# An RWKV-6 time mix with a quantised MLP on eight cores: six reorderings of instructions in a hand-ordered kernel

## The chip, the cores and the metric

The kernel runs on the eight cores of one Trainium2 chip. Every core computes two of the sixteen sequences and exchanges nothing with the others. The metric is the device time of the slowest core in microseconds (us), as the median of several executions. A profile of one execution on the slowest core goes with it. The engines are TensorE (PE, with its weight loads as PEld), VectorE (DVE), ScalarE (ACT), GpSimd (POOL) and SyncE (SP), which issues most of the transfers. Each engine has a queue of its own and works it off in order; semaphores hold an instruction until what it needs is there.

## The reference

Cut to what matters, with `x` of shape (16, 512, 256), sixteen heads of sixteen channels, and an MLP of width 1024:

```python
xn = layernorm(x)
# time mix
xx = shift(xn) - xn
m = tanh((xn + xx * maa_x) @ maa_w1)             # five ranks of 32
xw, xk, xv, xr, xg = (xn + xx * (maa_f + m_f @ maa_w2[f]) for f in "wkvrg")
r, k, v = xr @ W_r, xk @ W_k, xv @ W_v
g = silu(xg @ W_g)
wdec = exp(-exp(time_decay + tanh(xw @ decay_w1) @ decay_w2))
for t in range(T):                               # a state of 16 x 16 for each head
    kv = k[t, :, None] * v[t, None, :]
    y[t] = r[t] @ (S + faaaa[:, None] * kv)
    S = S * wdec[t][:, None] + kv
yn = (y - mean(y)) / sqrt(var(y) + GN_EPS)       # for each head
mix = (yn * gn_gamma + gn_beta) * g @ W_o
# MLP, with weights from integers and scales
h = layernorm(xn) * ln_gamma + ln_beta
z = silu(h @ fc1 + fc1_bias) @ fc2 + fc2_bias
out = x + mix + (xn + 0.5 * z)
```

`x + xn` is the residual that the kernel builds from `x` ahead of the two sums.

## The kernel before, in words

A core's 1024 tokens are four units of 256 tokens (`UNITS`), two for each sequence. The recurrence is done in blocks of eight tokens (`STEP`): within a block by pairs of tokens (`levels`, `scores`, `inside_first`, `inside_last`), over blocks by a scan of DVE on the state (`rises`, `even_rises`, `scan`), whose result is multiplied with the receptances in four groups (`times_r`, L1328, into `z_buf`) and summed over the state's rows by PE (`sum_y`, L636, into `y_ps`). PE's products go to a ring of seven banks in PSUM (`ring`). A table made by `tiles()` gives each tile its place in the ring, and so says which tile has to be read before a bank is written again (`bank_free`). ACT reads most tiles, and DVE those in `BY_VECTOR`.

The order of every engine is written out by hand. The loop `for s in range(1, UNITS - 1)` runs twice, for s = 1 and s = 2; each round works on three units at once. For unit s it turns keys and values (`keys_by_token`, `values_by_token`, L578 and L591), makes the states and their sums, and the MLP's first half (`mlp_in`, `mlp_silu`). For the next unit n = s + 1 it makes mixes, projections, decays and `levels`. For the unit before, q = s - 1, it finishes the group norm: variance on PE (`group_var`), its reciprocal on DVE (`inverse`, L1341 and L1344), the root on ACT (`deviation`, L971, for which a table is loaded), the root spread and turned by PE (`group_rstd`, L658), norm and gate on DVE (`group_norm` L1369, `gate` L1377), the output products on PE (`output`), and the sum on DVE. That sum starts from a residual that ACT makes from x (`residual` of ACT, L1003), to which DVE adds the MLP's bias (`residual` of DVE, L1174; for unit 0 also the early half of the MLP, L1181) and then the output tiles (`add_out`, L1188), after which SP stores it (`store`). `split_z` (L1152) makes the low half of the normalised MLP input, after ACT has made it (`z`, L860).

After the loop stands the tail for unit 3. There PE does the MLP's products of both token tiles (`final_start`, `mlp_products`, L665), then adds the mix's products (`mix_products`, L673) as soon as DVE has normalised the tile (`norm_last`, L1360 and L1362). In the loop of DVE the end of a round reads:

```python
                for g in range(GROUPS):
                    times_r(s, g)
                scale_mix(n, G_)
                group_norm(q)
                gate(q)
                ...
                levels(n)
                y_out(s)
                residual(q)
                add_out(q)
                split_z(n)
```

`scale_mix(n, G_)` (L1205) multiplies the gate's mix, which POOL then completes with an accumulating transfer (L442). `y_out` (L1337) adds the sums to y. At the start of the next round `inside_first` (L1262 to L1274) reads the banks of the scores; L1266 frees the bank that the mixes of PE (L512) need.

Of the kernel before, what the change touches and what calls it, by code (L numbers as in the profile page):

```python
# [11 lines left out]
ACT = mybir.ActivationFunctionType  # L12
# [49 lines left out]
def tiles():  # L62

    def of(u, *names):
        return [(name, u) for name in names]

    last = UNITS - 1
    order = of(0, "xn", "w1", *MIXES, "v") + of(1, "xn") + of(0, "td", "mg", "dw", "k", "r")
    order += of(1, "w1") + of(0, "g") + of(1, *MIXES) + of(2, "xn") + of(0, *SCORES, "kt", "vt", "z")
    order += of(1, "v", "td") + of(0, *RISES) + of(1, "k", "mg", "dw", "r")  # L70
    order += of(0, FCS[0]) + of(1, "g") + of(0, *FCS[1:3]) + of(2, "w1") + of(0, FCS[3]) + of(1, "z") + of(0, EARLY[0]) + of(1, *SCORES)
    for s in range(1, last):
        n, q = s + 1, s - 1
        order += of(s, "kt", "vt") + of(n, *MIXES) + of(s, FCS[0], *RISES, FCS[1]) + of(q, "var") + of(s, FCS[2])
        if n < last:
            order += of(n + 1, "xn")
        order += of(s, FCS[3])
        if q == 0:
            order += of(q, EARLY[1])
        order += of(n, "v", "td", "k") + of(q, "rstd") + of(n, "mg", "dw", "r") + of(q, *OUTS) + of(n, "g", "z")  # L80
        if n < last:
            order += of(n + 1, "w1")
        order += of(n, *SCORES)
    s, q = last, last - 1
    order += of(s, "kt", "vt", FCS[0]) + of(q, "var") + of(s, *RISES, *FCS[1:]) + of(q, "rstd")
    return order + of(q, *OUTS) + of(s, "var", "rstd")
# [23 lines left out]
def time_mix_and_mlp(nc, x, vectors, time_maa_w1, time_maa_w2, decay_w1, decay_w2, w_proj, w_o,  # L110
                     fc1_q, fc1_s, fc2_q, fc2_s, fc2_b, out):
    ctx = ExitStack()
    with ctx:
# [229 lines left out]
        def _(sp):  # L343
# [28 lines left out]
                sp.dma_start(sc1, spread(fc1_s.rearrange("a n -> (a n)"))).then_inc(fc1_loaded, 16)  # L372

            def store(u):
                drained(sp, OUTS[-1], u)
                sp.dma_start(out_v[:, u * TT:(u + 1) * TT], resid[u % 2][:, :, :]).then_inc(out_stored[u % 2], 16)

            def store_final(t):
# [87 lines left out]
        def _(pe):  # L466
# [192 lines left out]
                                               rstd_wide[:, t * CT:(t + 1) * CT].rearrange("p a j h -> p (a j h)"), ident[:])  # L659
                last.then_inc(tile_filled, 1)  # L660

            def mlp_products(out, q, t, alone=False):

                for f in range(FT):
                    last = nc.tensor.matmul(out, y1[q % 2][:, f, t * P:(t + 1) * P], fc2_sb[:, f], start=(f == 0),  # L665
                                            stop=(alone and f == FT - 1))
                return last
# [31 lines left out]
                output_mlp(q, t)  # L699
                output_mix(q, t)  # L700

            def final_start(t):

                u = UNITS - 1
                bank_free(pe, len(AT) + t)
                drained(pe, FCS[-1], u)
                mlp_products(final_ps[t][:, 0:C], u, t)

            def keep_clock(out, count):

# [41 lines left out]
            z_turn(1)  # L752
            early_mlp(0)
            scores(1)
            sum_y(0, 2)
            for s in range(1, UNITS - 1):
                n, q = s + 1, s - 1
                keys_by_token(s)
                values_by_token(s)
                if s == 1:  # L760
                    sum_y(q, GROUPS - 1)
                mixes(n)
                mlp_in(s, 0)
                rises(s)
                mlp_in(s, 2)
                group_var(q)
                mlp_in(s, 4)
                if n + 1 < UNITS:
                    xn_turn(n + 1)
                mlp_in(s, 6)  # L770
                if q == 0:
                    early_mlp(1)
                project(n, V_, "v")
                decay_rank(n)
                sum_y(s, 0)
                project(n, K_, "k")
                group_rstd(q)
                decay_out(n)
                sum_y(s, 1)
                project(n, R_, "r")  # L780
                sum_y(s, 2)
                output(q, 0)
                sum_y(s, 3)
                output(q, 1)
                project(n, G_, "g")
                z_turn(n)
                if n + 1 < UNITS:
                    rank(n + 1)
                scores(n)
# [18 lines left out]
            sum_y(u, 3)  # L808
            final_start(0)
            group_var(u)  # L810
            final_start(1)
            group_rstd(u)
            for t in range(TT):
                mix_products(final_ps[t][:, 0:C], u, t).then_inc(final_filled, 1)

# [1 line left out]
        def _(act):  # L817
# [239 lines left out]
            for s in range(1, UNITS - 1):  # L1057
                n, q = s + 1, s - 1
                keys_by_token(s)
                values_by_token(s)  # L1060
                for f in MIX_ORDER[:-1]:
                    mix(n, f)
                if s == 1:
                    squares(q)
                mlp_silu(s, 0)
                odd_rises(s)
                grows(s)
                mlp_silu(s, 2)
                mlp_silu(s, 4)
                if n + 1 < UNITS:  # L1070
                    xn(n + 1)
                mlp_silu(s, 6)
                if q == 0:
                    early_mlp(1)
                values(n)
                deviation(q)
                decay_rank(n)
                keys(n)
                mix(n, G_)
                decays(n)  # L1080
                receptances(n)
                if n + 2 < UNITS:
                    normalise(n + 2)
                second_norm(n)
                residual(q)
                gates(n)
                squares(s)
                z(n)
                if n + 1 < UNITS:
                    rank(n + 1)  # L1090
# [18 lines left out]
        def _(dve):  # L1109
# [59 lines left out]
            def residual(u):  # L1169
                dve.wait_ge(resid_part, u + 1)  # L1170
                if u == 0:
                    dve.wait_ge(tail_ready, 1)
                r = resid[u % 2][:, :, :]
                b2_in = tt(r, r, b2_sb[:, :].unsqueeze(1).to_broadcast([P, TT, C]), ALU.add)  # L1174
                if u > 0:
# [5 lines left out]
                    tt(r, r, early_sb[:, :, :], ALU.add).then_inc(resid_ready, 1)  # L1181

            def add_out(q):
                dve.wait_ge(resid_ready, q + 1)
                for t in range(TT):
                    dve.wait_ge(tile_filled, after(OUTS[t], q))
                    r = resid[q % 2][:, t]
                    nc.vector.scalar_tensor_tensor(r, bank(OUTS[t], q)[:, 0:C], 0.5, r, ALU.mult, ALU.add  # L1188
                                                   ).then_inc(dve_drained, 1)
# [190 lines left out]

            def final_out(t):
                u = UNITS - 1
                dve.wait_ge(resid_ready, u + 1)
                dve.wait_ge(final_filled, t + 1)  # L1384
                r = resid[u % 2][:, t]
                nc.vector.scalar_tensor_tensor(r, final_ps[t][:, 0:C], 0.5, r, ALU.mult, ALU.add  # L1386
# [61 lines left out]
            for s in range(1, UNITS - 1):  # L1448
# [9 lines left out]
                scan(s)  # L1458
                for g in range(GROUPS):
                    times_r(s, g)  # L1460
                scale_mix(n, G_)
                group_norm(q)
                gate(q)
                carry_over(s + 1)
                if n + 1 < UNITS:
                    shift(n + 1)
                    mix_rank(n + 1)
                levels(n)
                y_out(s)
                residual(q)  # L1470
                add_out(q)
                split_z(n)
            u = UNITS - 1
            q = u - 1
            inside_first(u)
# [9 lines left out]
            times_r(u, 3)  # L1485
            y_out(u, slice(0, CT // 2))
            y_out(u, slice(CT // 2, CT))
            residual(q)
            residual(u)
            gate_last(u)  # L1490
            add_out(q)
            inverse(u)
            for t in range(TT):
                norm_last(u, t)
            for t in range(TT):
# [47 lines left out]
```

## Time and profile before

| what | value |
|---|---|
| median of 3 runs | 184.89 us (184.71 to 184.89) |
| the profiled execution | 184.85 us |
| its span on the slowest core | 183.1 us |
| spans of the eight cores | 181.9 to 183.1 us |
| PE busy | 164.2 us, 90% |
| weight loads (PEld) busy | 124.7 us, 68% |
| DVE busy | 153.4 us, 84% |
| ACT busy | 114.3 us, 62% |
| POOL busy | 34.7 us, 19% |

The span is the time from the first to the last instruction on a core; the execution's own time has 1.75 us more around it. Busy shares are averages over stretches in which different engines are full, so they don't say which one sets the time at a given place. A group of rows names the engine, the line of the kernel, the output and the inputs by the program's names without buffer numbers.

### The profile page before, as it was taken

The page shows a single profiled execution, that of the slowest core. Times are in us where ns is not written, and L with a number is a line of the kernel's source. Part 1 is how long each engine was busy: PE and PEld are TensorE (multiplying, and loading weights), DVE is VectorE, ACT ScalarE, POOL GpSimd, SP SyncE. Part 2 cuts the span into 40 slices and gives each one's busy share as a digit, 9 for nine tenths or more (in the row PEclk, how much of TensorE's full clock was granted, in tenths as well). Part 3 has the DMA queues.
Part 4 walks back from the last instruction along what each step waited for, and adds up shares of the span by engine and source line. Part 5 has one row for each costly group of instructions (what it writes and reads, how often), then busy time and mean ns, then how long its engine had stood idle before and what let it go on. Part 6 is the DMA issues. An engine that isn't in the chain of part 4 may idle for free. (4 is left out here: it accounts for less than half of the span.)

```text
span 183.1 us, 4032 instructions; the slowest of 8 cores (181.9 to 183.1 us)
## 1 busy us (share of the span) xinstructions
PE 164.2 (90%) x1602; PEld 124.7 (68%) x1602; DVE 153.4 (84%) x263; ACT 114.3 (62%) x231; POOL 34.7 (19%) x67
## 2 busy tenths in 40 slices
PE   7669898789898967999999688999999999999974
PEld 6447685567786825898666457966778789675962
DVE  2397999999999999999969989999993299994723
ACT  3318589999974807982987479869810879900100
POOL 2639695050000000370020003700200000000000
PEclk9997999999999999999999999999999999999999
DMA  4799991052000000095004010950300100000101
GB/s 100 224 278 284 308 326 48 3 82 38 4 0 0 0 4 0 4 147 86 0 0 63 0 59 4 148 84 0 57 1 9 52 4 4 0 0 0 47 16 57
DMA packets 9523, 11.62 MB, mean 63 GB/s; under 512 B 960, under 2 KB 8992, under 8 KB 9248
## 3 DMA queue, kind: packets, MB, share of 16 engines
q1 hardware_dynamic: 6240, 8.21, 15.3%
q0 software_dynamic: 3264, 3.15, 12.0%
q8 instruction: 13, 0.21, 0.4%
q14 instruction: 6, 0.05, 0.1%
HBM read 7.16 MB, written 1.05 MB: 45 GB/s over the span
## 5 line engine op out<-in xcount | busy, mean ns | idle before, releaser
L1328 DVE TENSOR_TENSOR z_buf<-start,rk 128x2048 f32<-128x2048 f32 x16 | 35.9, 2286 | 0.1
L442 POOL DMA_DIRECT2D mixed<-xnT x12 | 14.9, 1766 | 85.3 <-DVE mixed L1205 85.3
L665 PE MATMUL ring<-fc_sb,y 128*128 128x256 f32 x128 | 29.5, 383 | 0.6 <-ACT y L989 0.6
L665 PEld LDWEIGHTS ring<-fc_sb,y 128*128 128x128 f32 x128 | 23.7, 190 | 5.3 <-issue 1.2
L472 PE MATMUL ring<-hT_hi,fc_hi 128*128 128x256 f32 x64 | 19.4, 304 | 0.0
L636 PE MATMUL y_ps<-z_buf,gather 128*32 128x256 f32 x256 | 17.1, 385 | 2.1 <-DVE z_buf L1328 2.1
L472 PE MATMUL ring<-hT_lo,fc_hi 128*128 128x256 f32 x64 | 18.0, 282 | 0.0
L472 PE MATMUL ring<-hT_hi,fc_lo 128*128 128x256 f32 x64 | 18.0, 281 | 0.0
L874 ACT ACTIVATE mixed<-ring,vec 128x256 f32<-128x256 f32 x40 | 15.7, 496 | 3.7 <-PE ring L512 2.5
L989 ACT ACTIVATE y<-ring,vec 128x256 f32<-128x256 f32 x32 | 13.7, 502 | 5.1 <-PE ring L472 5.0
L1205 DVE TENSOR_TENSOR mixed<-mixed,xx 128x512 f32<-128x512 f32 x20 | 13.1, 685 | 3.0 <-ACT mixed L874 3.0
L636 PEld LDWEIGHTS y_ps<-z_buf,gather 128*32 128x32 f32 x256 | 6.7, 109 | 10.4 <-DVE z_buf L1328 4.2
L472 PEld LDWEIGHTS ring<-hT_hi,fc_hi 128*128 128x128 f32 x64 | 12.1, 188 | 2.2 <-issue 1.7
L472 PEld LDWEIGHTS ring<-hT_lo,fc_hi 128*128 128x128 f32 x64 | 12.1, 189 | 0.1
L472 PEld LDWEIGHTS ring<-hT_hi,fc_lo 128*128 128x128 f32 x64 | 12.0, 188 | 0.0
L567 PE MATMUL ring<-e,head_ones 128*64 128x256 f32 (+2 forms) x64 | 9.1, 415 | 2.9 <-DVE resid L1188 1.7
L712 PE MATMUL y_ps<-early_sb 128*128 128x256 f32 x26 | 9.8, 545 | 1.2 <-DVE early_sb L1389 1.2
L930 ACT ACTIVATE vx<-ring,here 128x512 f32<-128x512 f32 x16 | 9.8, 709 | 0.9 <-PE ring L591 0.9
L1318 DVE TENSOR_TENSOR_SCAN start<-grow,start 128x1056 f32<-128x1056 f32 x4 | 9.3, 2326 | 0.2
L673 PE MATMUL ring<-wo_sb,y_sb 128*128 128x256 f32 x32 | 8.5, 392 | 1.0 <-DVE y_sb L1362 1.0
L712 PEld LDWEIGHTS y_ps<-early_sb 128*128 128x128 f32 x26 | 7.1, 286 | 3.3 <-DVE early_sb L1389 1.2
L953 ACT ACTIVATE g_sb<-ring 128x512 f32<-128x512 f32 x4 | 2.4, 598 | 10.9 <-PE ring L472 10.9
(150 smaller groups left out, 360.3 us busy)
## 6 DMA issues: line engine op xcount, KB each, us to landing
mixed<-xnT POOLq DMA_DIRECT2D x12, 256.0 KB, 5.1
y<-fc_q SPq DMA_DIRECT2D x1, 1024.0 KB, 11.5
y<-fc_s SPq DMA_DIRECT2D x1, 1024.0 KB, 15.5
fc_sb<-fc_q SPq DMA_DIRECT2D x1, 1024.0 KB, 14.9
sc<-fc_s SPq DMA_DIRECT2D x1, 1024.0 KB, 14.6
out<-resid SPq DMA_DIRECT2D x3, 256.0 KB, 2.4
x_sb<-x SPq DMA_DIRECT2D x2, 256.0 KB, 4.3
x_sb<-x SPq DMA_DIRECT2D x1, 512.0 KB, 10.1
```

The costliest lines, as they stand in the source:

```text
L442: nc.gpsimd.dma_start(mixed[f][:, :, :], xnT[:, :, tok(n, 1)], accum_op=ALU.add).then_inc(mix_added[f], 16)
L472: last = nc.tensor.matmul(ring[0:rows, AT[name, u] % RING, part], w, m, start=start, stop=stop)
L567: last = nc.tensor.matmul(ring[rows, AT[name, n] % RING, at:at + width], head_ones[:], e[:, a], start=True, stop=True)
L636: last = nc.tensor.matmul(y_ps[rows, g // 2], gather[:, k], z[:, i * 2 + lo, a], start=(k == 0), stop=(k == STRIPES - 1))
L665: last = nc.tensor.matmul(out, y1[q % 2][:, f, t * P:(t + 1) * P], fc2_sb[:, f], start=(f == 0), stop=(alone and f == FT - 1))
L712: nc.tensor.matmul(out, idle[:, 0:P], idle[:, :], start=True, stop=True)
L874: last = activation(mixed[f][:, a], pair(TILE_OF[f], n)[:, a], ACT.Identity, bias=vec[:, k:k + 1])
L930: last = activation(vx[:, i].rearrange("p t c -> p (t c)"), bank("vt", u), ACT.Copy, scale=here[:, i:i + 1])
L989: last = activation(y1[u % 2][:, f + k], pair(f"fc{f}", u)[:, k], ACT.Silu, bias=vec[:, FC1B + f + k:FC1B + f + k + 1])
L1205: tt(m, m, xx[n % 2][:, :, :], ALU.mult).then_inc(mix_scaled, 1)
L1318: nc.vector.tensor_tensor_scan(s, grow[:, :, :].rearrange("p l i -> p (l i)"), s, 0.0, ALU.mult, ALU.add).then_inc(scan_done, 1)
L1328: tt(z_of(u, g)[:, :, :, :], start[:, g * lanes:(g + 1) * lanes, 0:BLOCKS].unsqueeze(3).to_broadcast([P, lanes, BLOCKS, STEP]), rk[u % 2][ ...
```

## The change

It moves work in six places and adds one activation of a single element; nothing else is computed.

- Keys and values of unit 1 are turned on PE ahead of the third and fourth state sums of unit 0 instead of between them. The order of the tiles in the ring stays what it was.
- DVE does the group norm and gate of unit q ahead of the scaling of the next unit's gate mix.
- ACT makes the root of unit q (`deviation`) right behind the MLP's last activation of the round, ahead of the early MLP half and the values of the next unit. An activation of one element with the tanh follows it, so that the table for the tanh is loaded there.
- DVE adds the outputs to the residual, splits z, and only then adds the bias. The store waits for the bias (`resid_ready`) instead of the outputs, and the outputs wait for ACT's part of the residual (`resid_part`).
- In the tail DVE adds the bias of unit 2 behind the reciprocal of unit 3.
- In the tail PE turns unit 3's root behind the fifth of the eight products of the second token tile, and not behind the eighth.

The order on DVE in the round of unit 1, from the state products to the levels, before (the gate's mix is `mixed`, `y_sb` the output of the state, `start` the state at the blocks' starts):

```order
L1318 SCALAR_TENSOR_TENSOR start<-grow,start 128x1056
L1328 TENSOR_TENSOR z_buf<-start,rk 128x2048 x4
L1205 TENSOR_TENSOR mixed<-mixed,xx 128x512
L1369 SCALAR_TENSOR_TENSOR y_sb<-y_sb,vec,ring 128x256 x2
L1377 SCALAR_TENSOR_TENSOR y_sb<-y_sb,vec,g_sb 128x256 x2
```

and of the change:

```order
L1326 SCALAR_TENSOR_TENSOR start<-grow,start 128x1056
L1336 TENSOR_TENSOR z_buf<-start,rk 128x2048 x4
L1377 SCALAR_TENSOR_TENSOR y_sb<-y_sb,vec,ring 128x256 x2
L1385 SCALAR_TENSOR_TENSOR y_sb<-y_sb,vec,g_sb 128x256 x2
L1213 TENSOR_TENSOR mixed<-mixed,xx 128x512
```

The scaling has gone behind norm and gate, directly ahead of the shift that needs it.

The end of that round on DVE, before (`resid` is the residual, `b_sb` the bias, `early_sb` the early half of the MLP, `p` the products of the scores):

```order
L1337 TENSOR_TENSOR y_sb<-y_sb,y_ps 128x512
L1174 TENSOR_TENSOR resid<-resid,b_sb 128x512
L1181 TENSOR_TENSOR resid<-resid,early_sb 128x512
L1188 SCALAR_TENSOR_TENSOR resid<-ring,resid 128x256 x2
L1152 TENSOR_TENSOR hT_lo<-hT,hT_hi 128x512
L1262 TENSOR_TENSOR y_sb<-ring,v_sb 128x512
L1263 TENSOR_TENSOR p<-ring,v_sb 128x256
L1266 TENSOR_TENSOR p<-ring,v_sb 128x512
```

and of the change:

```order
L1345 TENSOR_TENSOR y_sb<-y_sb,y_ps 128x512
L1196 SCALAR_TENSOR_TENSOR resid<-ring,resid 128x256 x2
L1158 TENSOR_TENSOR hT_lo<-hT,hT_hi 128x512
L1182 TENSOR_TENSOR resid<-resid,b_sb 128x512
L1189 TENSOR_TENSOR resid<-resid,early_sb 128x512
L1270 TENSOR_TENSOR y_sb<-ring,v_sb 128x512
L1271 TENSOR_TENSOR p<-ring,v_sb 128x256
L1274 TENSOR_TENSOR p<-ring,v_sb 128x512
```

The outputs' sums have come up behind y's, and the two adds to the residual stand between the split and the first product of the scores.

The tail of PE before (`fc_sb` and `y_1` are the MLP's second product, `y_sq` the squares, `wo_sb` the output weight):

```order
L665 MATMUL ring<-fc_sb,y_1 128x256 x8
L649 MATMUL ring<-head_mean,y_sq 128x16 x4
L665 MATMUL ring<-fc_sb,y_1 128x256 x8
L658 MATMUL ring<-ident,rstd_wide 128x128 x2
L673 MATMUL ring<-wo_sb,y_sb 128x256 x4
```

and of the change:

```order
L669 MATMUL ring<-fc_sb,y_1 128x256 x8
L651 MATMUL ring<-head_mean,y_sq 128x16 x4
L669 MATMUL ring<-fc_sb,y_1 128x256 x5
L660 MATMUL ring<-ident,rstd_wide 128x128 x2
L669 MATMUL ring<-fc_sb,y_1 128x256 x3
L677 MATMUL ring<-wo_sb,y_sb 128x256 x4
```

The two transposes of the root have moved up by three products.

The diff, with the table of the ring's order left out:

```diff
             def store(u):
-                drained(sp, OUTS[-1], u)
+                sp.wait_ge(resid_ready, u + 1 + (u == UNITS - 2))
...
-            def mlp_products(out, q, t, alone=False):
+            def mlp_products(out, q, t, meanwhile=None, alone=False):
                 for f in range(FT):
+                    if meanwhile and f == FT * 5 // 8:
+                        meanwhile()
...
             scores(1)
+            keys_by_token(1)
+            values_by_token(1)
             sum_y(0, 2)
+            sum_y(0, GROUPS - 1)
             for s in range(1, UNITS - 1):
                 n, q = s + 1, s - 1
-                keys_by_token(s)
-                values_by_token(s)
-                if s == 1:
-                    sum_y(q, GROUPS - 1)
+                if s > 1:
+                    keys_by_token(s)
+                    values_by_token(s)
...
-            final_start(1)
-            group_rstd(u)
+            final_start(1, meanwhile=lambda: group_rstd(u))
...
                 mlp_silu(s, 6)
+                deviation(q)
+                activation(warm[:], one[:, 0:1], ACT.Tanh)
                 if q == 0:
                     early_mlp(1)
                 values(n)
-                deviation(q)
                 decay_rank(n)
...
             def residual(u):
                 dve.wait_ge(resid_part, u + 1)
...
+                if u < UNITS - 1:
+                    drained(dve, OUTS[-1], u)
...
             def add_out(q):
-                dve.wait_ge(resid_ready, q + 1)
+                dve.wait_ge(resid_part, q + 1)
...
             def final_out(t):
                 u = UNITS - 1
-                dve.wait_ge(resid_ready, u + 1)
+                dve.wait_ge(resid_ready, u)
...
-                scale_mix(n, G_)
                 group_norm(q)
                 gate(q)
+                scale_mix(n, G_)
...
                 y_out(s)
-                residual(q)
                 add_out(q)
                 split_z(n)
+                residual(q)
...
-            residual(q)
             residual(u)
             gate_last(u)
             add_out(q)
             inverse(u)
+            residual(q)
```

## Rows read from the trace of the kernel before

**Rows 1.** Windows: stretch, its length, busy us of each engine (instructions), clock, DMA.

```profile
56.00:92.00 36.00, 32.62 (x376) 25.39 (x370) 35.21 (x50) 22.73 (x48) 4.90 (x4) 1.00 0.21 30
...
107.00:129.00 22.00, 20.75 (x284) 16.55 (x282) 21.62 (x30) 18.94 (x39) 4.90 (x4) 1.00 0.37 57
129.00:146.00 17.00, 17.00 (x115) 12.72 (x114) 10.22 (x22) 7.38 (x13) 1.20 (x1) 1.00 0.16 32
```

**Rows 2.** The chain that ended last: start, us, engine, tile and line.

```profile
155.88 4.50 DVE z_buf L1328 x2
...
160.43 1.07 PE y_ps L636 x16
...
173.52 3.55 PE ring L665 x16
177.07 0.23 PE ring L658 x2
...
178.33 2.01 PE ring L673 x8
```

**Rows 3.** Timeline around 71: start, us, engine, instruction, [idle before, and who ended it].

```profile
71.53 1.15 PE L512 MATMUL ring<-m_sb,w_sb 32*128 32x256 f32 x16 [0.97 <-DVE p L1266]
```

**Rows 4.** Timeline, 82 to 98: the round of unit 1.

```profile
82.73 8.94 DVE L1328 TENSOR_TENSOR z_buf<-start,rk 128x2048 f32<-128x2048 f32 x4
...
91.06 0.38 PE L658 MATMUL ring<-ident,rstd_wide 128*128 128x128 f32 x2
...
93.44 0.69 DVE L1205 TENSOR_TENSOR mixed<-mixed,xx 128x512 f32<-128x512 f32 x1 [1.77 <-ACT mixed L874]
...
95.49 0.60 ACT L915 ACTIVATE rk<-ring 128x512 f32<-128x512 f32 x1 [0.70 <-PE ring L472]
95.78 0.66 DVE L1145 TENSOR_TENSOR xx<-xnT 128x512 f32<-128x512 f32 x1
...
97.28 0.68 DVE L1220 TENSOR_TENSOR e<-e,rk 128x512 f32<-128x512 f32 x1
```

**Rows 5.** Timeline, 103 to 115: that round's end and the next one's start.

```profile
103.01 0.68 DVE L1337 TENSOR_TENSOR y_sb<-y_sb,y_ps 128x512 f32<-128x512 f32 x1
...
105.06 0.76 DVE L1188 SCALAR_TENSOR_TENSOR resid<-ring,resid 128x256 f32<-128x256 f32 x2
...
105.53 1.08 PE L567 MATMUL ring<-e,head_ones 128*64 128x512 f32 x4 [1.69 <-DVE resid L1188]
...
106.27 0.69 DVE L1152 TENSOR_TENSOR hT_lo<-hT,hT_hi 128x512 fp32r<-128x512 f32 x1 [0.46 <-ACT hT_hi L860]
...
106.88 0.68 DVE L1262 TENSOR_TENSOR y_sb<-ring,v_sb 128x512 f32<-128x512 f32 x1
...
108.64 1.15 PE L512 MATMUL ring<-m_sb,w_sb 32*128 32x256 f32 x16 [0.55 <-DVE p L1266]
...
114.64 2.16 DVE L1309 SCALAR_TENSOR_TENSOR start<-ring,parity,start 128x128 f32<-128x128 f32 x8 [0.21 <-ACT start L946]
```

**Rows 6.** Timeline, 119 to 146: the round of unit 2.

```profile
119.48 0.84 ACT L989 ACTIVATE y<-ring,vec 128x256 f32<-128x256 f32 x2 [0.60 <-PE ring L472]
...
122.11 0.59 PEld L636 LDWEIGHTS y_ps<-z_buf,gather 128*32 128x32 f32 x16 [0.38 <-DVE z_buf L1328]
...
123.55 1.28 ACT L879 ACT_TABLE_LOAD   x1
...
124.85 0.38 ACT L879 ACTIVATE tdh<-ring 128x256 f32<-128x256 f32 x1
...
125.28 0.18 PEld L538 LDWEIGHTS ring<-tdh,w2g_sb 64*128 64x128 f32 x1 [0.19 <-ACT tdh L879]
...
145.11 0.69 DVE L1152 TENSOR_TENSOR hT_lo<-hT,hT_hi 128x512 fp32r<-128x512 f32 x1 [4.28 <-ACT hT_hi L860]
```

**Rows 7.** Timeline, 174 to 175: the last root.

```profile
174.24 0.42 ACT L971 ACTIVATE rstd_wide<-var_inv 128x256 f32<-128x256 f32 x1 [3.67 <-DVE var_inv L1344]
```

More of the change, by code:

```diff
@@ L70, in tiles @@
     order += of(1, "v", "td") + of(0, *RISES) + of(1, "k", "mg", "dw", "r")
-    order += of(0, FCS[0]) + of(1, "g") + of(0, *FCS[1:3]) + of(2, "w1") + of(0, FCS[3]) + of(1, "z") + of(0, EARLY[0]) + of(1, *SCORES)
+    order += of(0, FCS[0]) + of(1, "g") + of(0, *FCS[1:3]) + of(2, "w1") + of(0, FCS[3]) + of(1, "z") + of(0, EARLY[0]) + of(1, *SCORES) + of(1, "kt", "vt")
     for s in range(1, last):
         n, q = s + 1, s - 1
-        order += of(s, "kt", "vt") + of(n, *MIXES) + of(s, FCS[0], *RISES, FCS[1]) + of(q, "var") + of(s, FCS[2])
+        if s > 1:
+            order += of(s, "kt", "vt")
+        order += of(n, *MIXES) + of(s, FCS[0], *RISES, FCS[1]) + of(q, "var") + of(s, FCS[2])
         if n < last:
@@ L700, in output, with final_start @@
                 output_mix(q, t)
-            def final_start(t):
+            def final_start(t, meanwhile=None):
                 u = UNITS - 1
@@ L706, in final_start @@
                 drained(pe, FCS[-1], u)
-                mlp_products(final_ps[t][:, 0:C], u, t)
+                mlp_products(final_ps[t][:, 0:C], u, t, meanwhile)
             def keep_clock(out, count):
@@ L754, in _ @@
             scores(1)
+            keys_by_token(1)
+            values_by_token(1)
             sum_y(0, 2)
+            sum_y(0, GROUPS - 1)
             for s in range(1, UNITS - 1):
                 n, q = s + 1, s - 1
-                keys_by_token(s)
-                values_by_token(s)
-                if s == 1:
-                    sum_y(q, GROUPS - 1)
+                if s > 1:
+                    keys_by_token(s)
+                    values_by_token(s)
                 mixes(n)
```

## The prediction

> **What bounds the kernel now.** I read the windows first, then the chain that ended last, then the timeline at each place that the change touches. Times are us from the start of the span. In the windows [rows 1] the reader is to see that VectorE (DVE) is the full engine while the units' states are made: 35.21 of 36 us from 56 to 92, and 21.62 of 22 from 107 to 129. From 129 to 146 it has 10.22 of 17, and TensorE (PE) is full with 17.00. So a wait of PE that is removed in the first two stretches is worth nothing unless DVE comes sooner as well, and in the third one it is the other way about. The chain [rows 2] shows the end: DVE's second product of state and receptance for the last unit is done at 155.88 + 4.50 = 160.38, PE starts its sum at 160.43, and from there PE runs without a hole to 177.30, waits 1.03 us for the normalised tile, and does the last products from 178.33. The end thus moves with two things only: when DVE delivers at 160.38, and that hole of 1.03 us.
>
> **Turned keys and values of unit 1 ahead of a state sum: 0.** PE's next work after them, the mixes of unit 2, starts at 71.53 after a wait of 0.97 us for DVE's L1266, which frees a bank of the scores [rows 3]. That read stands in a queue of DVE that has no hole [rows 1], and nothing in that queue waits for the turned keys, the values or the sum. PE will wait more just before 71.53 and less earlier. ScalarE (ACT) copies the keys sooner, but its next work needs the mixes. The cover is DVE's queue; without it, up to the 0.97 us would come back.
>
> **Unit 1's round: group norm and gate ahead of the gate's mix.** DVE ends its four state products at 82.73 + 8.94 = 91.67 and then waits 1.77 us, to 93.44, for ACT's mix of the gate [rows 4]. The root's tile leaves PE at 91.06 + 0.38 = 91.44, so norm and gate can start at 91.67. They take what lies between 93.44 and 95.78 less 0.60 for the scaling, 1.74 us, and end at 93.4, so the scaling starts at 93.44 as before. What follows it comes 1.74 us sooner, L1145 at 94.04, and the levels at L1220, which stand 97.28 - 95.78 = 1.50 us behind, could start at 95.54. They also need ACT's copy of the receptances, done at 95.49 + 0.60 = 96.09. PE loses a wait of 0.19 us on the tanh ahead of it, seen at the same place of the next round [rows 6], so the copy ends at about 95.90 and the levels start at 95.95: 1.33 us sooner instead of 1.74.
>
> **The same round's end: outputs and split ahead of the bias.** y's add moves from 103.01 to 101.68 [rows 5]. The split of z (L1152) starts 106.27 - 103.01 = 3.26 us behind it, because ACT squares y and makes z in between. So the split starts at 104.94, while DVE has finished the outputs at about 103.0: a new hole of 1.9 us. Only then come the two adds to the residual. They cost 105.06 - 103.01 - 0.60 = 1.45 us and used to lie in front of the outputs, where ACT's work covered all but 0.46 us. Behind the split nothing covers them: 104.94 + 0.61 + 1.45 = 107.0 for unit 2's first score product (L1262), against 106.88, where 0.61 is the step from the split to it. I take 0.05 us late, as part of the 1.45 is the wait of an add for the one before it. The whole 1.33 us is given back. PE's wait of 1.69 us at 105.53 (a bank that the outputs free) goes, and comes back at once in front of the mixes, which start at 108.64 after a wait for L1266 again. That read stands where it stood. PE's own queue was ready some 2 us sooner, and that moves nothing but ACT's copies and a DVE wait of 0.21 us at 114.64, which I count as gone because ACT's mixes now start when PE's end.
>
> **Unit 2's round: PE sets the pace.** PE's sum waited at 122.11 for DVE's first product [rows 6], so it gains what DVE gains, 0.21 - 0.05 = 0.16 us. The 0.19 us wait at 125.28 for the tanh goes too, since ACT now makes the root before the values. PE is then full until its gate product, and ACT's z and DVE's split follow from that, so the split at 145.11 comes 0.35 us sooner. Norm ahead of scaling brings nothing here, as the scaling did not wait. The one add to the residual used to lie inside DVE's wait of 4.28 us; now it stands between the split and the last unit's first product. It costs 0.61 us (the step of that split, same shape) to 0.72 us (half of the 1.45): I take 0.65. DVE's path to 160.38 is therefore 0.65 - 0.35 = **0.30 us longer**. Ends: 0.1 and 0.75, the latter if neither small wait of PE gives anything.
>
> **ACT's new order.** The added one-element tanh and the earlier root come ahead of the values of the next unit. In unit 2's round ACT is free for them at 119.48 + 0.84 = 120.32 at the latest. Load, root, load, tanh, copy of the values and the tanh of the decay are 1.28 + 0.42 + 1.28 + 0.2 + 0.60 + 0.38 = 4.16 us, each from such a row [rows 6, 7, 4], the one-element tanh being put at about half the root's 0.42. They end by 124.5, and PE needs the last at 125.28 - 0.35 = 124.9, so at least 0.4 us are to spare. In the row the load at 123.55 takes 1.28 us and the tanh starts at 124.85, right behind it. The Trainium skill (ScalarE: Activation LUTs, What ACT_TABLE_LOAD costs) puts a switch at about 2.66 us, as the load is followed by a drain; by it ACT would need 2.76 us more for the two switches, and the sum would be that of the second rival below. The trace disagrees: no drain stands behind this load.
>
> **The tail: the last root amid the products.** ACT has the root at 174.24 + 0.42 = 174.66 [rows 7], and PE reaches the place behind five of the eight products at 173.52 + 5/8 x 3.55 = 175.74 [rows 2], so the transpose need not wait. The tile then becomes a normalised one 178.33 - 177.07 = 1.26 us later, at 177.0, and PE is busy with the three products left until 177.30. The hole of **1.03 us** goes whole, and everything behind follows. The residual of unit 2, now behind the last reciprocal, lies in DVE's wait for the root, and its store goes out behind it, still ahead of the last stores: nothing. Ends: 0.9, if half of the transposes' 0.23 us becomes a hole between the products, and 1.03.
>
> **Sum.** +0.30 - 1.03 = -0.73 us. The profiled execution took 184.85 us, 0.04 under the median of 184.89, so **184.1 us**. About 0.2%, 0.37 us, is what a measurement here can tell from no change. The likeliest case's own range is 183.7 to 184.5.
>
> **Rivals.**
> 1. *Slower: the adds behind the split are not paid for.* Place: DVE, unit 1's round. The forecast pays for 1.33 us of adds with 1.33 us of norm and gate done in DVE's wait, and the margin of that is 91.67 - 91.44 = 0.23 us. If the levels gain only g, everything of DVE up to 160.38 is 1.33 - g later: -0.73 + 1.33 - g. With g = 0 it is 185.45, and slower from g below 0.23. For it: the thin margin. Against: PE's transpose waits for nothing on DVE. 8%.
> 2. *Slower: the switches of ACT are longer than the row says.* Beyond the 0.4 us to spare PE's decay products wait, and DVE's end with them; with 2.76 us more they are up to 2.4 us late, up to 186.5. Against: both loads of the trace are 1.28 us with nothing behind. 3%. That is the page's rule named above.
> 3. *PE's waits count in full.* 1.69 + 0.97 + 0.19 + 1.03 = 3.9 us, 181.0. Against: the wait on L1266, behind a full DVE. 4%.
> 4. *The tail's root comes no sooner*, because PE waits there or the norm is late: 184.85 + 0.30 = 185.15, no change. It needs the root at 175.74 + 1.03 = 176.8, 2.1 us later than it was. 5%.
> 5. *The adds cost their full price and PE's small waits give nothing*: 0.75 - 0.9 = -0.15, 184.7, no change. 12%.
> 6. *More reaches the end*: the add of unit 2 is hidden after all (0.65, 183.45), and PE, whose queue is ready 2 us sooner in unit 1's round, passes on as much again as the 0.35 counted: 183.1 to 183.5. 10%.
>
> The forecast has the other 58%, of which 5 lie within 0.2%. So faster 53 + 4 + 10 = 67%, same 5 + 5 + 12 = 22%, slower 11%. The range 183.0 to 184.9 leaves out rivals 1 to 4, 20%.
>
> **What would show it.** Right: the group norm of unit 0 starts at about 91.7; the split of unit 2 has a wait of nearly 2 us on ACT's z; PE waits about 2.7 us for L1266 ahead of unit 2's mixes; the last unit's first score product comes about 0.3 us later than 145.72 (0.61 behind 145.11); the last products start where the MLP's end. Wrong: mixes well ahead of 108.6, a last product of states ahead of 160.4, a hole left ahead of the last products, or a decay product that waits for ACT's tanh.

## The result and the profile after

The changed kernel took **185.75 and 186.09 us**, the kernel before 184.81 us as median of 4 (184.71 to 184.89): a ratio of 1.0061, interval 1.0036 to 1.0085. It is 0.6% slower, where the prediction had 184.1 us and 0.4% faster. Some executions, of the kernel before too, had two to eight cores at a mean granted clock of 0.82 to 0.86; such executions are left out, and where too few are left (keep_clock, adds_first, norm_tail and tail_only) spans of single cores with a whole clock are compared.

The page of the changed kernel, slice by slice of 4.6 us (TensorE's busy tenths, then the clock granted to it in tenths):

```profile
PE   7669896979898967999999859999999979999993
...
PEclk9999999999999999999999966999999996999999
```

The clock row has 6 in the slices from about 106 to 115 us and again at about 152. Before, the clock was 1.00 in every stretch of [rows 1]. By cores (span, mean clock), where the one with the lowest clock is the slowest:

```profile
core 0: 183.9 us, clock 0.972
core 1: 181.7 us, clock 0.991
...
core 6: 182.5 us, clock 0.981
core 7: 181.9 us, clock 0.991
```

Windows of TensorE around the end of unit 1's round (stretch, length, busy us, instructions, clock, DMA share, GB/s), on two cores (of core 0 also the piece from 108 to 111):

```profile
core 0: us, PE busy (x), PEclk, DMA share, GB/s
104.00:120.00 16.00, 13.35 (x208) 0.79 0.49 81
...
108.00:111.00 3.00, 3.00 (x22) 0.50 0.00 0
...
core 1: us, PE busy (x), PEclk, DMA share, GB/s
104.00:120.00 16.00, 13.30 (x222) 1.00 0.44 73
```

And the timeline of TensorE there, core 0 first, then core 1 (start, us, instruction, [idle before, and who ended it]):

```profile
107.64 2.09 PE L514 MATMUL ring<-m_sb,w_sb 32*128 32x256 f32 x16 [2.65 <-DVE p L1274]
...
150.17 2.20 PE L610 MATMUL ring<-vx,kt_sb 32*32 32x128 f32 x128 [1.00 <-ACT y L994]
```

```profile
108.46 1.15 PE L514 MATMUL ring<-m_sb,w_sb 32*128 32x256 f32 x16 [2.65 <-DVE p L1274]
```

Both cores stand still for the same 2.65 us ahead of unit 3's mixes (the prediction calls them unit 2's; in the round of s = 2 they are those of n = 3). On core 1 the mixes then take 1.15 us, as in [rows 5]; on core 0 they take 2.09, that is at 1.2 instead of 2.4 GHz. Ahead of L610, the products of values and keys (`rises`), both wait again, 1.00 and 0.97 us, and about 1.3 us after L610 starts core 0 falls a second time. Behind the first fall the product of the states follows late, and VectorE, which core 1 shows at 114.17 without a wait, waits on core 0:

```profile
115.32 2.16 DVE L1317 SCALAR_TENSOR_TENSOR start<-ring,parity,start 128x128 f32<-128x128 f32 x8 [1.85 <-ACT start L951]
```

Core 0's whole program is 0.84 us ahead of core 1's at unit 1's state products (81.55 against 82.39), so 115.32 is 1.99 us late. At the last unit's state products (157.35 against 155.80) it is 2.39 late, and at the end of its span 3.0 us (183.9 + 0.84 - 181.7).

In this execution five of the eight cores lose clock after the first 20 us: cores 3 and 4 between 60 and 80 us (0.91 in that stretch), cores 0, 5 and 6 between 104 and 120, and cores 0 and 6 once more between 146 and 160. Not all fall at once: on core 6 the mixes start at 107.62 behind a wait of 2.66 us and still take 1.15, and the clock is down from about 108.9. Cores 1, 2 and 7 lost some only in the first 20 us (0.91), as cores of the kernel before do too. A mean clock of 0.991 can thus stand for one short fall or for such a start.

The Trainium skill (TensorE: Matmul & The Clock Gate, What's actually happening) says that "the default state is throttled, and activity releases the throttle". The rows agree in that the clock is at 0.50, which is 1.2 GHz, directly behind a standstill on core 0, though only some cores fall.

**Core 1, whose clock is whole from 60 to 165 us, shows the steps of the prediction.** VectorE:

```profile
91.24 0.86 DVE L1377 SCALAR_TENSOR_TENSOR y_sb<-y_sb,vec,ring 128x256 f32<-128x256 f32 x2
...
95.76 0.69 DVE L1228 TENSOR_TENSOR e<-e,rk 128x512 f32<-128x512 f32 x1 [0.47 <-ACT rk L920]
...
104.77 0.69 DVE L1158 TENSOR_TENSOR hT_lo<-hT,hT_hi 128x512 fp32r<-128x512 f32 x1 [1.91 <-ACT hT_hi L865]
...
106.70 0.68 DVE L1270 TENSOR_TENSOR y_sb<-ring,v_sb 128x512 f32<-128x512 f32 x1
...
114.17 2.15 DVE L1317 SCALAR_TENSOR_TENSOR start<-ring,parity,start 128x128 f32<-128x128 f32 x8
...
144.43 0.69 DVE L1158 TENSOR_TENSOR hT_lo<-hT,hT_hi 128x512 fp32r<-128x512 f32 x1 [4.27 <-ACT hT_hi L865]
```

ScalarE, in the round of unit 2:

```profile
119.49 1.28 ACT L976 ACT_TABLE_LOAD   x1
120.79 0.42 ACT L976 ACTIVATE rstd_wide<-var_inv 128x256 f32<-128x256 f32 x1
121.22 1.28 ACT L1079 ACT_TABLE_LOAD   x1
122.51 0.20 ACT L1079 ACTIVATE warm<-one 128x1 f32<-128x1 f32 x1
...
123.10 0.38 ACT L884 ACTIVATE tdh<-ring 128x256 f32<-128x256 f32 x1
```

And the chain that ended last:

```profile
160.35 1.07 PE y_ps L638 x16
...
173.44 2.25 PE ring L669 x10
175.70 0.22 PE ring L660 x2
175.92 1.30 PE ring L669 x6
177.21 1.75 PE ring L677 x8
```

This core's state products of unit 1 start at 82.39 where [rows 4] have 82.73, so 0.34 us is added before its times are set beside those of before.

- Levels (L1228): 95.76 + 0.34 = 96.10 against 97.28, 1.18 us sooner (predicted 1.33).
- The hole on VectorE ahead of the split (L1158): 1.91 us (1.9).
- Unit 2's first score product (L1270): 107.04 against 106.88, 0.16 late (0.05).
- The wait of 0.21 us at L1317 is gone, as predicted, and the split of the last unit is 0.34 us sooner than at 145.11 (0.35).
- The last unit's sum (L638): 160.69 against 160.43, 0.26 late (0.30).
- The last products: 177.55 against 178.33. Less the 0.26, the tail's hole gave 1.04 us (1.03). The products themselves take 1.75 instead of 2.01.
- ScalarE's two switches take 1.28 us each with the next activation right behind, and its tanh ends at 123.48; TensorE's product with it starts at 124.61 on this core. The Trainium skill's 2.66 us for a switch (ScalarE: Activation LUTs, What ACT_TABLE_LOAD costs) is not seen here either, and the second rival is out.

Together 0.26 - 1.04 - 0.26 = -1.04 us. So with the clock whole the change is worth more than the -0.73 of the sum, and the loss lies wholly in the clock.

### The profile page after: what moved, and what is told of

It is laid out like the page before. It is cut to its first block, busy times and chain, and to the rows that moved or that the text cites. A ratio compares the mean times of both kernels' runs of the same rounds, so it can differ in the third digit from the quotient of the medians.

```text
span 183.9 us, 4036 instructions; the slowest of 8 cores (181.7 to 183.9 us)
## 1 busy us (share of the span) xinstructions
PE 165.3 (90%) x1602; PEld 126.6 (69%) x1602; DVE 153.5 (83%) x263; ACT 114.8 (62%) x233; POOL 34.3 (19%) x67
## 4 chain that ended last, share of the span: by engine, by line
PE 55%; DVE 15%; issue 3%; ACT 2%; DVEq 0%; ACTq 0%
PE ring L474 19%; PE ring L669 14%; PE y_ps L638 6%; DVE z_buf L1336 5%; PE ring L677 4%; PE ring L610 3%; PE ring L514 2%; PE ring L651 1%; DVE start L1326 1%; DVE fc_sb L1173 1%; PE ring L569 1%; PE ring L540 1%; PE ring L527 1%; ACT vx L935 1%; PE ring L490 1%
## 5 line engine op out<-in xcount | busy, mean ns | idle before, releaser
L474 PE MATMUL ring<-hT_hi,fc_hi 128*128 128x256 f32 x64 | 20.6, 322 | 0.0
L474 PE MATMUL ring<-hT_lo,fc_hi 128*128 128x256 f32 x64 | 19.1, 298 | 0.0
L474 PE MATMUL ring<-hT_hi,fc_lo 128*128 128x256 f32 x64 | 19.0, 297 | 0.0
L638 PE MATMUL y_ps<-z_buf,gather 128*32 128x256 f32 x256 | 16.9, 385 | 1.4 <-DVE z_buf L1336 1.4
L474 PEld LDWEIGHTS ring<-hT_hi,fc_hi 128*128 128x128 f32 x64 | 13.1, 205 | 2.7 <-issue 2.2
L474 PEld LDWEIGHTS ring<-hT_lo,fc_hi 128*128 128x128 f32 x64 | 13.2, 207 | 0.1
L474 PEld LDWEIGHTS ring<-hT_hi,fc_lo 128*128 128x128 f32 x64 | 13.1, 205 | 0.0
L638 PEld LDWEIGHTS y_ps<-z_buf,gather 128*32 128x32 f32 x256 | 6.8, 109 | 9.1 <-DVE z_buf L1336 3.2
L1317 DVE SCALAR_TENSOR_TENSOR start<-ring,parity,start 128x128 f32<-128x128 f32 x32 | 8.6, 342 | 1.8 <-ACT start L951 1.8
L610 PE MATMUL ring<-vx,kt_sb 32*32 32x128 f32 x512 | 8.3, 304 | 1.8 <-ACT y L994 1.0
L514 PE MATMUL ring<-m_sb,w_sb 32*128 32x256 f32 x64 | 5.5, 466 | 4.4 <-DVE p L1274 3.9
```

The costliest lines, as they stand in the source:

```text
L474: last = nc.tensor.matmul(ring[0:rows, AT[name, u] % RING, part], w, m, start=start, stop=stop)
L610: last = nc.tensor.matmul(to, kt_sb[tokens, t, keys], vx[tokens, :, t, keys], start=True, stop=True)
L638: last = nc.tensor.matmul(y_ps[rows, g // 2], gather[:, k], z[:, i * 2 + lo, a], start=(k == 0), stop=(k == STRIPES - 1))
```

## The experiments

The clock theory: TensorE's granted clock falls behind the new standstills, and that alone makes the kernel slower. The main rival, the vector theory: the residual adds behind the split lengthen VectorE's path (the prediction's rivals 1 and 5), and the clock is a by-product. "Fallen" below is a core whose mean clock is 0.982 or less over its span, "whole" one with 0.998 or more. A core in between, mostly at 0.991, may have lost clock at its start or in one later fall; only the trace of a profiled execution tells which, so the counts leave single falls out. Of the changed kernel's 16 cores in the two executions above 6 have fallen (14 of 28 where the other cores of its remaining executions are counted too, as in the expectation of keep_clock_b), and the 6 whole ones of the 28 have spans of 180.8 to 181.1 us. Of the kernel before, none of 288 cores in 36 executions of two of the three sets of experiments has fallen, and in its profiled execution no core lost clock between 20 and 180 us. Its whole cores have a median of 181.9, 182.2 and 182.1 us in the three sets.

### Filling the standstills: keep_clock, keep_clock_b

```diff
+            def keep_busy(name, u, count):
+                bank_free(pe, AT[name, u])
+                for _ in range(count):
+                    nc.tensor.matmul(bank(name, u)[:, 0:C], ident[:], wp_sb[1][:, 0], start=True, stop=True)
...
             sum_y(0, 2)
+            keep_busy("mv", 2, 8)                    # keep_clock_b: 2
             sum_y(0, GROUPS - 1)
+            keep_busy("mv", 2, 8)                    # 2
...
+                if s > 1:
+                    keep_busy("mv", n, 20)           # 5
                 mixes(n)
...
+            keep_busy(RISES[-1], u, 7)               # 2
             rises(u)
```

> The changed kernel with its order untouched, and products of the identity with a weight matrix, 128x256 each, thrown into a bank that the next stage overwrites, placed where TensorE would stand still: 8 behind the second and 8 behind the third sum of unit 0's outputs, 20 ahead of unit 3's mixes, 7 ahead of unit 3's score products. Results are unchanged. Clock theory (the new standstills of TensorE are what brought its granted clock to the lower level): no stretch of any core between 60 and 165 us lies near 0.50 any more, the mixes products of unit 3 take about 1.1 instead of 2.09 us, and the time falls from 185.9 to 183.6 to 184.4 us. Vector theory (the residual adds behind the split lengthen VectorE's path, and the clock is a by-product): the clock may be whole, but the time stays at 185.5 to 186.

A miss: the whole cores' spans are 193.1 to 193.8 us (before, on that chip, 181.9). TensorE's rows on such a core:

```profile
67.66 3.72 PE L717 MATMUL ring<-wk_sb,ident 128*128 128x256 f32 x16
...
110.46 8.80 PE L717 MATMUL ring<-wk_sb,ident 128*128 128x256 f32 x40
```

Each filler product is two passes of 0.22 us, so 20 of them are 8.80 us in a wait of 2.65. The fillings became the path; the run tells nothing of the clock's price.

> As keep_clock, with the filling cut to what the standstills hold (a filler product of two passes took 0.44 us there, not the 0.12 it was sized by): 2 behind each of unit 0's sums, 5 ahead of unit 3's mixes, 2 ahead of unit 3's score products. Clock theory: no core falls to 0.96 to 0.98, as half of the changed kernel's cores did, the slowest core's span is 180.8 to 181.8 us instead of 183.9 and the time 182.8 to 183.8. Vector theory: the clock may be whole, but the slowest span stays at 183 to 184 and the time at 185.5 to 186.

183.95 us as median (183.68 to 184.03, 5 executions), ratio 0.9947 [0.9934, 0.9960]. None of 40 cores has fallen. Windows and timeline of a core:

```profile
60.00:165.00 105.00, 103.32 (x1111) 1.00 0.19 32
```

```profile
108.91 1.15 PE L514 MATMUL ring<-m_sb,w_sb 32*128 32x256 f32 x16 [0.49 <-DVE p L1285]
```

The wait is down to 0.49 us, the mixes take 1.15, and nothing of VectorE's order was touched: its hole ahead of the split is 1.93 us still. In the profiled execution no core lost clock between 20 and 180 us. The whole cores have 181.0 us as median, as in the changed kernel (180.8 to 181.1), so the filling shows its effect on the clock alone. Between 1.0061 and 0.9947 lies the price of the clock, 1.1% or 2.1 us. The clock theory holds, and the vector theory falls. The time is 0.15 us above the expected range, as the slowest cores (181.9 to 182.2 us) are not whole; in the profiled execution those at 0.991 lost their clock in the first 20 us. It comes near the prediction's 184.1, but with work added that computes nothing, and with 0.26 us gained behind the tail's hole that the sum did not have.

### Which edit makes the standstills: no_keys, keys_only, adds_late_only

no_keys takes the first edit back, keys_only makes it alone in the kernel before (with the ring's table to match):

```diff
             scores(1)
+            keys_by_token(1)                         # - in no_keys, + in keys_only
+            values_by_token(1)
             sum_y(0, 2)
+            sum_y(0, GROUPS - 1)
```

adds_late_only is the kernel before with this, and the waits that go with it:

```diff
                 y_out(s)
-                residual(q)
                 add_out(q)
                 split_z(n)
+                residual(q)
```

> The changed kernel with one edit taken back: unit 1's turned keys and values stand behind unit 0's sum again. Prediction's step: the move is worth nothing, so the time of the changed kernel, 185.7 to 186.1 us. Clock theory, two ways: if the earlier keys and values are what thins TensorE's work around the sums, no core falls in the stretch from 60 to 80 us, but the standstill of 2.65 us ahead of unit 3's mixes is still there, and with it a fall in some cores there: slowest span 182 to 184 us. Should no core fall at all, the keys were the cause: slowest span 181 to 182.

185.56 us (184.80 to 187.15 in ten executions), 1.0052 [1.0029, 1.0075]. From 60 to 80 us the clock is whole on every core. Further on, TensorE waits 2.65 us for L1270 as in the changed kernel, and 42 of 80 cores have fallen. The slowest spans are 183.0 to 185.3 us, where 182 to 184 was expected, and from the changed kernel (1.0061) the run does not differ clearly. On one of the three cores that fell in the profiled execution:

```profile
60.00:80.00 20.00, 17.20 (x268) 1.00 0.18 26
104.00:120.00 16.00, 13.36 (x215) 0.89 0.51 82
146.00:160.00 14.00, 13.03 (x199) 0.88 0.07 21
```

> The kernel before with one edit: unit 1's turned keys and values ahead of unit 0's sums. Prediction's step: 0, so a slowest span of 182.5 to 183.2 us and a time of 184.7 to 185.0. Clock theory: nothing is done sooner by it, so it gives nothing; if the thinner work between 64 and 72 us is enough for the clock to fall, a core or two shows 0.98 and is 1 to 2 us longer than the rest.

186.86 us (185.10 to 187.46 in eight), 1.0090 [1.0060, 1.0120]. So the edit that was costed at 0 makes the kernel slower alone. Its order moves no time: the whole cores' median is 182.0 us against 182.2 before. But 11 of 64 cores have fallen, and in the profiled execution the falls lie between 69 and 80 us. Core 6, then core 3:

```profile
67.03 1.07 PE L638 MATMUL y_ps<-z_buf,gather 128*32 128x256 f32 x16 [0.30 <-DVE z_buf L1332]
69.23 1.07 PE L638 MATMUL y_ps<-z_buf,gather 128*32 128x256 f32 x16 [1.13 <-DVE z_buf L1332]
71.56 2.09 PE L514 MATMUL ring<-m_sb,w_sb 32*128 32x256 f32 x16 [1.25 <-DVE p L1270]
```

```profile
70.33 1.15 PE L514 MATMUL ring<-m_sb,w_sb 32*128 32x256 f32 x16 [1.25 <-DVE p L1270]
```

Before, TensorE stood still here for 1.78 and 0.97 us [rows 3], with a sum, the turned keys and values and the other sum in between:

```profile
67.02 1.07 PE L636 MATMUL y_ps<-z_buf,gather 128*32 128x256 f32 x16 [1.78 <-DVE z_buf L1328]
```

Now it is 0.30, 1.13 and 1.25 with one sum between each two. The total is the same (2.75 and 2.68). The place of the work among the waits has changed.

> The kernel before with one edit: the residual and bias adds behind the split of z, in the loop (norm, keys, root and tail as before). Prediction's price: 1.33 to 1.45 us on VectorE's path to the inside of unit 2, and less ahead of it, where the second rank product comes 1.45 us sooner: a time 1.2 to 1.5 above the kernel before if it is paid in full, 186.0 to 186.4; 0.1 to 0.5 above where the gain ahead of it is kept. Clock theory: TensorE waits for the rank product no longer than before, so no core's clock falls.

188.44 us (188.13 to 188.63, four executions), 1.0192 [1.0176, 1.0207]: above both ranges, and the expectation of a whole clock was wrong. Two cores, 1 and 6, at the same place:

```profile
108.73 2.09 PE L514 MATMUL ring<-m_sb,w_sb 32*128 32x256 f32 x16 [3.32 <-DVE p L1270]
```

```profile
108.77 1.15 PE L514 MATMUL ring<-m_sb,w_sb 32*128 32x256 f32 x16 [3.32 <-DVE p L1270]
```

The wait is 3.32 us, longer than the changed kernel's, as no earlier norm brings the read sooner, and the banks of the outputs are free sooner here too. 20 of 32 cores have fallen. The two whole ones have 183.3 us, 1.1 above before: that is the adds' price on the path, and the other 2.5 us of the loss goes with the clock.

### Undoing the adds: adds_first, adds_first_b

The changed kernel with one line moved:

```diff
                 add_out(q)
-                split_z(n)
                 residual(q)
+                split_z(n)
```

> The changed kernel with one call moved back: the residual and bias adds stand between the outputs and the split of z again, all else as changed. VectorE then reaches its second rank product about as late as it came to it with a hole of 1.9 us, so that the hole takes up the adds: the wait of TensorE ahead of unit 3's mixes is worked out as 2.65 - 1.9 + 1.45, some 1 to 2.2 us by which of them overlap. Clock theory: with the shorter wait the clock falls in fewer cores or not at all there, and the time is 182.5 to 184.5 us; if the waits around unit 0's last two sums also count, a core or two still falls, and it is 184.5 to 185.5. Vector theory: 183 to 184.5 us with or without a fall of the clock.

> The kernel of adds_first once more, beside a kernel before whose cores run at the whole clock. The wait ahead of unit 3's mixes is 1.3 us and that ahead of unit 3's score products 0.4 (2.65 and 1.0 in the changed kernel). Clock theory: falls remain only around unit 0's sums, where keys_only has them, in 1 core in 5 to 1 in 10; slowest span 180.5 to 183 us, time 182 to 184.5 with a wide scatter. Vector theory: 182.0 to 182.6 and no scatter.

In the first run the whole cores have 178.9 to 179.4 us, against 181.9 of the kernel before. In the second: 183.51 us (181.94 to 184.53, twelve executions), 0.9915 [0.9888, 0.9942], whole cores 179.2 as median, 13 of 96 fallen. The wait ahead of unit 3's mixes on a whole core of the first run:

```profile
106.24 1.15 PE L514 MATMUL ring<-m_sb,w_sb 32*128 32x256 f32 x16 [1.32 <-DVE p L1274]
```

It is half of 2.65, that ahead of L610 (the score products of the expectations) is 0.37 (1.0), and in the second run's profile no fall is left there: its fallen core lost its clock between 69 and 80 us, where keys_only loses it. Against the changed kernel's whole cores (180.8 to 181.1) this is 1.7 to 1.9 us. The prediction charged the adds 1.33 + 0.05 us in unit 1's round and 0.65 in unit 2's, 2.03 in all; its 0.30 for unit 2 already has 0.35 of gains taken off, which stay without the adds.

### The gains alone: tail_only, norm_tail, norm_root_tail

In the kernel before, tail_only (with `meanwhile` in `mlp_products` as in the change):

```diff
-            final_start(1)
-            group_rstd(u)
+            final_start(1, meanwhile=lambda: group_rstd(u))
```

> The kernel before with one edit: the last unit's transposed root is set amid the second tile's MLP products instead of behind them. Prediction's term: minus 1.03 us, so 183.6 to 184.0 us. If the root or the buffer for it is late again, the hole only moves and it is 184.6 to 184.9.

Whole cores (only three) 180.8 to 181.3 us against a median of 181.9 before: 0.6 to 1.1 us for the term of 1.03. norm_tail has this as well:

```diff
-                scale_mix(n, G_)
                 group_norm(q)
                 gate(q)
+                scale_mix(n, G_)
```

> The kernel before with two of the five edits: group norm and gate ahead of the scaling, and the last transposed root set amid the MLP products. Keys and values, residual adds and ScalarE's root stand as before. By the sum of the prediction the norm gives some 1.3 us and the tail 1.03 us: 182.0 to 183.0 us by both theories if the clock stays whole. Should the group norm's gain not reach the end: 183.6 to 184.0 us. Should the earlier norm alone bring the clock down: 184 or more.

Whole cores 179.6 us as median of 16, 2.3 under before (predicted 1.33 + 1.03 = 2.36), one fallen core in 28. The group norm's gain reaches the end if nothing takes it back.

And norm_root_tail this too:

```diff
+                deviation(q)
+                activation(warm[:], one[:, 0:1], ACT.Tanh)
                 if q == 0:
                     early_mlp(1)
                 values(n)
-                deviation(q)
```

> The kernel of norm_tail with ScalarE's root ahead of the early MLP, values, decay rank and keys of the next unit, as the change has it. Prediction's step: the root is not waited for, so nothing: 182.0 to 182.4 us, the time of norm_tail (cores at the whole clock 179.6 us there). If the root was what stood ahead of VectorE's group norm in the new order, up to 0.5 less: 181.4 to 182.0.

182.16 us (182.04 to 182.21), 0.9851 [0.9839, 0.9864], none of 32 fallen; whole cores 179.9, 2.2 under before. So the root's place on ScalarE is worth nothing, as predicted.

### What is left without the two edits: adds_first_no_keys, adds_first_keep

adds_first_no_keys is adds_first with the first edit, that of unit 1's keys and values, taken back.

> The kernel of adds_first with unit 1's keys and values back behind unit 0's sum: left of the change are group norm and gate, ScalarE's root, the outputs ahead of the adds' wait only by the release, and the tail. Clock theory: the stretch from 60 to 80 us is the kernel before's again, so no core falls there, and the time is 181.8 to 182.6 us without scatter. If the keys were worth something after all (rival to the prediction's zero): 0.3 to 1 us above adds_first where no core falls.

181.85 us (181.79 to 182.03), **0.9837 [0.9825, 0.9850]**, none of 32 fallen, whole cores 179.2 as in adds_first_b: the keys are worth nothing in either direction but through the clock. This version beats both kernels, the changed one by about 4 us. The adds lie in the hole that the change opened on VectorE:

```profile
101.21 0.75 DVE L1192 SCALAR_TENSOR_TENSOR resid<-ring,resid 128x256 f32<-128x256 f32 x2
102.09 0.69 DVE L1178 TENSOR_TENSOR resid<-resid,b_sb 128x512 f32<-128x512 f32 x1
102.82 0.69 DVE L1185 TENSOR_TENSOR resid<-resid,early_sb 128x512 f32<-128x512 f32 x1
103.87 0.69 DVE L1154 TENSOR_TENSOR hT_lo<-hT,hT_hi 128x512 fp32r<-128x512 f32 x1 [0.36 <-ACT hT_hi L861]
```

Of the 1.91 us of waiting 0.36 is left, and the split comes no later: 22.40 us behind the start of unit 1's state products, against 22.38 on core 1 of the changed kernel. The whole cores are also 0.7 us below those of norm_root_tail (179.9). The traces place 0.46 of that: on core 2 of either run the last add starts 94.77 against 95.23 us behind those state products. 0.27 of this is won ahead of unit 2's state products, where VectorE's wait of 0.20 us for ACT's start is gone, and 0.19 by unit 3's split; from the last state products on both take the same. So the outputs ahead of the bias gave this part, the bias of unit 2 in the tail gave nothing, and the rest is not placed.

adds_first_keep adds filler to this kernel:

```diff
+                keep_busy("mv", n, 2)
                 mixes(n)
```

> The kernel of adds_first_no_keys with two filler products ahead of the mixes of units 2 and 3 (0.88 us of the waits of 0.97 and 1.3 us there). Clock theory: if adds_first_no_keys keeps the whole clock, the same time within 0.1 per cent; if it falls in some cores, this one does not and is the faster. Vector theory: the same time in any case.

182.06 to 183.03 us in four executions, 0.9867 [0.9850, 0.9884], none fallen: 0.3% above the kernel without the filling, with intervals that just touch, where the same time was expected. The whole cores have 179.2 us as median in both, so the difference is not the fillers' own time; what it is stays open. The clock needed no help here.

## Why the prediction was wrong

**The step that failed** is the prediction's sentence that PE's wait "comes back at once in front of the mixes" and "moves nothing but ACT's copies and a DVE wait of 0.21 us", and with it the keys' "PE will wait more just before 71.53 and less earlier", costed at 0. Both foresaw the standstill, the first to the tenth of a microsecond (about 2.7 us; 2.65). Both counted a longer or differently placed wait of TensorE, off the critical path there, as free. It wasn't: behind it the clock fell to half in some cores, TensorE's next products took up to twice as long, VectorE then waited 1.85 us for it, and the metric is the slowest of eight cores. keep_clock_b shows it: with the standstills filled and nothing else touched, 2.1 us come back. No rival of the prediction had this. The rows could have raised it only as a question, as they showed no fall behind waits of up to 1.78 us in that stretch.

**The keys' move, 0**: right as order (182.0 against 182.2 us of whole cores; 179.2 in both adds_first kernels), wrong in effect (keys_only, +0.9%).

**Norm and gate, and the adds that give it back**: right in mechanism. The levels came 1.18 instead of 1.33 us sooner, and the adds behind the split took it back and 0.16 us more (0.05). Rivals 1 and 5 fall: on whole cores the sum is better than forecast, not worse.

**Unit 2's round, +0.30**: 0.26. **ScalarE's order, 0**: right. **The tail, -1.03**: -1.04, and another 0.26 for the last products, which no longer wait between tiles; the sum had no term for that. Rivals 2, 4 and 6 are out as well, and rival 3 by the kept wait at L1274.

**What stays open.** What exactly brings the clock down is not settled. The same waits leave it whole in one core and halve it in the next. In the changed kernel's profiled execution the three cores that lost some clock in the first 20 us lost none later, and the other five all did; no_keys shows the same (five and three). But in adds_late_only cores 2 and 7 lost clock at both times and core 6 at neither, and in keys_only core 6 lost it at both and cores 3, 5 and 7 at neither. Whether an early loss keeps a later one away was not tested.

## What to carry to other kernels

A wait on TensorE is not free merely because another engine sets the pace: where an edit gathers its waits or thins the work between them, look at the granted clock of every core, in windows around that place, before the order is judged. Compare cores with and without a fall inside one execution; that separates the order's worth (here -1.0 us) from the clock's price (here +2.1). Work that leaves a covered place needs another cover: the adds belonged in the hole that the earlier norm had opened.

## What the runs showed of the hardware

- The clock fell behind a single wait of 2.65 us, at once or about a microsecond into the work that followed (no_keys: three of eight cores in the profiled execution, and again behind a later wait of 0.97 us; by mean clock 42 of 80 cores). It fell behind 0.30, 1.13 and 1.25 us with one sum between each two (keys_only: by mean clock 11 of 64 cores). Behind 1.78 and 0.97 us with more work between (the kernel before) it fell in none of eight cores in the profiled execution, and by mean clock in none of 288. Up to the later wait, the total of idle time is the same within 0.1 us in all three.
- Two falls cost one core 3.0 us against another of the same execution without any after the first 20 us.
- Filler products of 128x256 took two passes of 0.22 us in this form; the products of the MLP's first half, which are of the same size, took one of 0.12.
